# Two-layer graph network on one core: the node normalization between the layers as a seven-step pipeline over three engines, with single-pass transposing turns

## The chip, the cores and the metric
The kernel runs on one core of a Trainium2 chip. The metric is the device time in microseconds, the median of the runs. Engines in the profile: PE is TensorE's matmul, PEld its weight load, DVE is VectorE, ACT is ScalarE, POOL is GpSimd, SP is SyncE. POOL's queue issues the indirect DMAs (gathers).

## The reference, cut to what matters
There are 12,500 nodes with 32 features and 200,000 edges sorted by destination.

```python
h = jnp.maximum(_layernorm(x), 0.0)
x = x + L0(h, src, dst, edge_attr_4, edge_attr_32, W1, b1, W2, b2, si_w0, si_w1)
h = jnp.maximum(_layernorm(x), 0.0)
x = x + (1.0 + eps) * h + segment_sum(h[src], dst)
```
L0 computes 256 weights per edge with a two-stage perceptron from 32 edge features, multiplies them with the gathered row `h[src]` and the four `edge_attr_4` values into a 32-feature message, sums the messages by destination, and adds a product of `h` with two 8x8 matrices.

## The kernel before, in words
Nodes are padded to 12,544: node = 98 x partition + slot, so `x_nm` is 128 partitions x 98 slots x 32 features. `acc_sb` holds sums by destination the other way round: feature in the partition, node along the free dimension.

**Beginning.** DVE and ACT normalize `x`; SP writes the rows to `table_1` in memory. POOL prepares `src_part` (source node / 98) and `key` with passes over 784 elements (98 pairs x 8 tiles). PE turns `h_nm` four slots at a time (L687, a transposing product) and multiplies by the self-interaction matrices (L680); DVE adds the result to `x_nm` (L915).

**Layer one.** Edges are taken in 196 groups of 1024, two per trip of the loop. POOL gathers eight times 128 rows per group (L412) once DVE is through with the products of two groups before. PE makes the edge weights (L705, L718), DVE the messages (L1012 to L1075, its last multiplication of products L1044), ACT scales and makes one-hot rows, PE sums the messages of a group by destination in a window of 128 nodes (L651), DVE adds that to `acc_sb` (L997), rows 0 to 31.

**Seam.** `to_node_major(0)` turns the accumulator: for each slot a product (L663) whose stationary operand is `acc[k][:, s:NODES:SLOTS]`, 128 nodes that are 98 floats apart, with an identity. DVE adds 16 slots at a time to `x_nm` (L1103) and normalizes: mean (L1106), center (L1108), variance (L1116) of ACT's squares, reciprocal (L1119) of ACT's root, scale (L1121), and splits each value into three bf16 parts that sum to it (L1126 to L1133), then adds (1 + eps) h to `x_nm` (L1135). SP writes the split rows to `table_2` chunk by chunk. Meanwhile POOL finishes the keys (L429 to L460) and zeroes rows 0 to 31 of `acc_sb` (L463), since layer two uses rows 0 to 95 of it.

**Layer two.** The other half of the edges is counted in place of being gathered. Per pair of groups POOL gathers 8 x 128 rows of `table_2` (L490), PE counts edges by source part and key (L783), ACT copies the counts out (L605) to `space_nodes` for even pairs and `space_edges` for odd ones, PE multiplies them with `h_split` (L759), and two window sums reach `acc_sb` (L1197, L1203). `space_nodes` also holds `h_nm` and `scratch`, so the first copy waits for the whole normalization (`s_x3`).

**Tail.** `to_node_major(1)` turns and sums three parts with `stack_identity` (three 32x32 identities below each other), DVE adds (L1093), SP stores chunks of 16 slots.

The order of the work is written out by hand in each engine's program; semaphores tie them together. All DVE instructions run in program order, and so do those of each other queue.

## Time and profile before
| what | us |
|---|---|
| median of 3 runs | 3256.06 |
| lowest and highest | 3255.64, 3257.62 |
| the profiled execution | 3260.36 |
| its span | 3258.6 |
| layer one: first gather to last issue | 31.62 to 2036.54 |
| seam: first turning product to first gather of layer two | 2052.85 to 2131.31 |
| tail: first turning product to end | 3208.30 to 3258.6 |

The span runs from the first to the last instruction. In a row of the timeline the first number is the start and the second the time; what stands in brackets is how long the engine was idle before it, and who released it. In a row of groups, busy time and the mean of one instruction stand left of the second bar, idle time before them and the releasers right of it. PE's records overlap, so its pace is read from starts or counts in a window, not from the duration of one.

### The profile page before, as it was taken

The page shows a single profiled execution, that of the slowest core. Times are in us where ns is not written, and L with a number is a line of the kernel's source. Part 1 is how long each engine was busy: PE and PEld are TensorE (multiplying, and loading weights), DVE is VectorE, ACT ScalarE, POOL GpSimd, SP SyncE. Part 2 cuts the span into 40 slices and gives each one's busy share as a digit, 9 for nine tenths or more (in the row PEclk, how much of TensorE's full clock was granted, in tenths as well). Part 3 has the DMA queues.
Part 4 walks back from the last instruction along what each step waited for, and adds up shares of the span by engine and source line. Part 5 has one row for each costly group of instructions (what it writes and reads, how often), then busy time and mean ns, then how long its engine had stood idle before and what let it go on. Part 6 is the DMA issues. An engine that isn't in the chain of part 4 may idle for free.

```text
span 3258.6 us, 77559 instructions
## 1 busy us (share of the span) xinstructions
PE 2567.2 (79%) x21243; PEld 1961.8 (60%) x21244; DVE 2522.3 (77%) x5147; ACT 2116.3 (65%) x4649; POOL 2385.3 (73%) x2393
## 2 busy tenths in 40 slices
PE   5777777777777777777777777668888898988989
PEld 4555555555555555555555555647677777767778
DVE  7888888888888888888888888767676676776762
ACT  4666666666666666666666666068788788888882
POOL 7777777777777777777777777567777777777771
PEclk9999999999999999999999999589999999999997
DMA  3111111111111111111111111011111111111110
GB/s 96 29 27 28 28 28 28 28 28 28 28 28 28 28 28 28 28 28 28 28 28 28 28 28 27 20 28 19 18 18 19 18 19 18 19 18 19 19 19 24
DMA packets 177936, 86.18 MB, mean 26 GB/s; under 512 B 112719, under 2 KB 175504, under 8 KB 177552
## 3 DMA queue, kind: packets, MB, share of 16 engines
q0 software_dynamic: 75264, 45.11, 7.9%
q1 hardware_dynamic: 102642, 40.70, 4.9%
q8 instruction: 15, 0.25, 0.0%
q14 instruction: 15, 0.12, 0.0%
HBM read 79.98 MB, written 5.63 MB: 26 GB/s over the span
## 4 chain that ended last, share of the span: by engine, by line
POOL 35%; issue 27%; DVE 13%; DMA 10%; PE 8%; ACT 3%; POOLq 2%; DVEq 2%; ACTq 1%; SPq 0%
POOL z_split L412 20%; POOL z_split L490 15%; DMA z_split<-table,idx 10%; DVE space_edges L1044 5%; DVE space_edges L1037 3%; PE win_bank L651 3%; ACT space_keys L559 3%; PE banks L663 2%; DVE space_edges L1029 1%; PE last_bank L759 1%; PE banks L783 1%; POOLq L468 1%; DVEq L992 1%; DVEq L950 0%; ACTq L544 0%
## 5 line engine op out<-in xcount | busy, mean ns | idle before, releaser
L412 POOL DMA_INDIRECT z_split<-table,idx x1568 | 1502.3, 958 | 504.6 <-issue 466.0
L490 POOL DMA_INDIRECT z_split<-table,idx x784 | 814.1, 1038 | 268.3 <-issue 233.3
L718 PE MATMUL banks<-w_sb,space_edges 128*128 128x256 f32 x3136 | 761.9, 395 | 265.8 <-DVE space_edges L1044 262.7
L718 PEld LDWEIGHTS banks<-w_sb,space_edges 128*128 128x128 f32 x3136 | 576.7, 193 | 425.1 <-ACT space_edges L536 180.8
L559 ACT ACTIVATE space_keys<-z_split,sh 128x24 f32<-128x24 f32 x1568 | 342.9, 301 | 749.3 <-DMA z_split<-table,idx 749.3
L651 PE MATMUL win_bank<-onehot,space_keys 128*32 128x128 f32 x3136 | 380.8, 275 | 232.7 <-issue 221.6
L783 PE MATMUL banks<-space_keys,is_part 128*128 128x396 bf16 x2352 | 529.1, 334 | 36.2 <-DVE space_keys L1183 29.2
L651 PEld LDWEIGHTS win_bank<-onehot,space_keys 128*32 128x32 f32 x3136 | 327.6, 110 | 321.3 <-issue 320.6
L605 ACT ACTIVATE space_edges<-banks 128x1188 bf16<-128x1188 f32 x392 | 429.4, 1165 | 109.8 <-PE banks L783 109.8
L605 ACT ACTIVATE space_nodes<-banks 128x1188 bf16<-128x1188 f32 x392 | 429.0, 1162 | 100.3 <-PE banks L783 92.4
L544 ACT ACTIVATE space_edges<-neg_iota,neg_loc 128x128 f32<-128x128 f32 x1568 | 477.6, 392 | 0.6 <-DVE fallback_rows L941 0.6
L1037 DVE TENSOR_TENSOR space_edges<-banks,space_keys 128x768 f32<-128x768 f32 x392 | 373.1, 952 | 115.5 <-ACT space_keys L559 115.5
L1055 DVE TENSOR_REDUCE space_keys<-space_edges 128x256 f32<-128x2048 f32 x196 | 445.5, 2273 | 0.0
L1183 DVE TENSOR_SCALAR space_keys<-iota_key,key 128x1188 bf16<-128x1188 f16 x786 | 415.9, 529 | 0.2 <-issue 0.2
L705 PE MATMUL banks<-space_keys,w_sb 128*64 128x256 f32 x1568 | 380.4, 385 | 0.0
L1181 DVE TENSOR_SCALAR is_part<-iota_part,src_part 128x128 bf16<-128x128 f16 x786 | 218.8, 278 | 140.2 <-PE banks L783 114.7
L759 PEld LDWEIGHTS last_bank<-h_split,space_nodes 128*96 128x96 bf16 x4802 | 272.8, 125 | 78.2 <-ACT space_nodes L605 38.1
L759 PEld LDWEIGHTS last_bank<-h_split,space_edges 128*96 128x96 bf16 x4802 | 273.8, 125 | 61.8 <-ACT counted_sb L597 20.0
L759 PE MATMUL last_bank<-h_split,space_nodes 128*96 128x96 bf16 x4802 | 278.8, 208 | 20.1 <-ACT counted_sb L597 19.8
L705 PEld LDWEIGHTS banks<-space_keys,w_sb 128*64 128x64 f32 x1568 | 198.5, 136 | 157.5 <-issue 64.7
L759 PE MATMUL last_bank<-h_split,space_edges 128*96 128x96 bf16 x4802 | 280.9, 209 | 2.8 <-ACT counted_sb L597 1.3
L1044 DVE TENSOR_TENSOR space_edges<-banks,space_keys 128x512 f32<-128x512 f32 x392 | 266.1, 679 | 0.0
(137 smaller groups left out, 2295.8 us busy)
## 6 DMA issues: line engine op xcount, KB each, us to landing
z_split<-table,idx POOLq DMA_INDIRECT x2352
space_keys<-in_edge_t SPq DMA_DIRECT2D x196, 128.0 KB
idx<-in_src SPq DMA_DIRECT2D x294, 4.0 KB
sh<-in_sh SPq DMA_DIRECT2D x196, 16.0 KB
table<-h_split SPq DMA_DIRECT2D x6, 384.0 KB, 2.3
x_nm<-in_x SPq DMA_DIRECT2D x1, 1568.0 KB, 6.4
table<-space_nodes SPq DMA_DIRECT2D x1, 1568.0 KB, 5.1
out_nodes<-x_nm SPq DMA_DIRECT2D x6, 256.0 KB, 2.0
```

What stands on the lines that cost most here:

```text
L412: pool.indirect_dma_start(out=z[j][:, t, :], out_offset=None, in_=table_dram, in_offset=bass.IndirectOffsetOnAxis(ap=idx[j][:, t:t + 1], a ...
L490: pool.indirect_dma_start(out=z_split[u][:, t, :], out_offset=None, in_=table_2, in_offset=bass.IndirectOffsetOnAxis(ap=idx[u][:, t:t + 1] ...
L544: act.activation(distance[:, t, :], neg_iota[:, :], ACT.Abs, scale=-1.0, bias=neg_loc[:, bass.ds(g * TILES + t, 1)]).then_inc(s_distance, 1)
L559: act.activation(z_v[:, t // 4, :, t % 4, :], z[j][:, t, 0:3 * MUL].rearrange("p (m i) -> p m i", m=3), ACT.Copy, scale=sh_sb[j][:, t, 0:1 ...
L605: act.activation(counts[u][:, :, t, :].rearrange("p (b s) n -> p b s n", b=3), counts_ps[t % 2][:, :, 0:BANK_KEYS].rearrange("p b (s n) -> ...
L651: mm = pe.matmul(win_ps[rows_of[k], :], rows[:, t, :], onehot[:, t, :], start=(t == 0), stop=(t == TILES - 1))
L705: mm = pe.matmul(hid_ps[q][0:D_MLP, b * SUB:(b + 1) * SUB], w1_sb[:, 2 * q + b, :], edge_sb[j][:, :], start=True, stop=True)
L718: mm = pe.matmul(w_ps[q][:, t, :], hid[q][:, t * P:(t + 1) * P], w2_sb[:, :], start=True, stop=True)
L759: mm = pe.matmul(counted_ps, counts[1 - u][:, s, :, :].rearrange("p t n -> p (t n)"), h_split[:, s, :], start=(s == 0), stop=(s == SLOTS - 1))
L783: mm = pe.matmul(counts_ps[t % 2][:, b, 0:BANK_KEYS], is_part[b4][:, :], is_key[b4][:, b * BANK_KEYS:(b + 1) * BANK_KEYS], start=True, sto ...
L1037: dve.tensor_tensor(prod_bc[q][:, :, 0:3, :, :].rearrange("p t m o i -> p m t (o i)"), w[:, :, 192:256].unsqueeze(1).broadcast_to([P, 3, 4 ...
L1055: dve.tensor_reduce(sums[:, :, :, :].rearrange("p t c o -> p (t c o)"), products_bc.rearrange("p (n i) -> p n i", i=MUL), AX.X, ALU.add).t ...
```

## The change
- Both turns use `pe.transpose` (one instruction a slot). The first turn writes seven steps (16, 16, 16, 16, 16, 12, 6 slots) to six banks of PSUM and waits only from the seventh on. The last turn puts out all 96 rows, 15 slots at a time over three banks; DVE sums the three parts with reductions (L1149 of the new file) into `total` and adds that.
- Layer one accumulates in rows 96 to 127 of `acc_sb`, layer two in 0 to 95. POOL's memset at the seam and `stack_identity` are gone.
- Normalization: DVE keeps add, mean, center, variance, reciprocal and scale, interleaved over two steps. ACT makes parts 0 and 1 (`high`, `middle`), POOL the two subtractions; the residual additions move into DVE's first pair of layer two.
- POOL's preparation of quotient and key rounds with a constant and needs no correction afterwards; the rest of the key (`key_steps`) and `columns` stand on DVE behind the first four messages of layer one.
- Counts go to `space_edges` first, so ACT's copies of pair 0 do not wait for the residual additions.

The diff, cut to its core:
```diff
+STEPS = [0, 16, 32, 48, 64, 80, 92, SLOTS]
+BANK_SLOTS = 5
+OUT_CHUNK = 3 * BANK_SLOTS
...
-                  for space in (space_nodes, space_edges)]
+                  for space in (space_edges, space_nodes)]
...
-        rows_of = [slice(0, D), slice(0, SPLIT)]
-        acc_sb = sb("acc_sb", [SPLIT, NODES + WIN])
+        rows_of = [slice(SPLIT, P), slice(0, SPLIT)]
+        acc_sb = sb("acc_sb", [P, NODES + WIN])
...
-            pool.wait_ge(s_nm[0], CHUNKS)
-            pool.memset(acc[0], 0.0).then_inc(s_rezero, 1)
-            pool.wait_ge(s_table[1], 16 * CHUNKS)
+            for c, (a, b) in enumerate(zip(STEPS, STEPS[1:])):
+                pool.wait_ge(s_high, c + 1)
+                pool.tensor_tensor(scratch[:, a:b, :], h_nm[:, a:b, :], part[0][:, a:b, :], ALU.subtract)\
+                    .then_inc(s_rest, 1)
+                pool.wait_ge(s_middle, c + 1)
+                pool.tensor_tensor(part[2][:, a:b, :], scratch[:, a:b, :], part[1][:, a:b, :], ALU.subtract)\
+                    .then_inc(s_split, 1)
+            pool.wait_ge(s_table[1], 16 * (len(STEPS) - 1))
...
+            for c in range(n_steps + 2):
+                if 0 <= c - 1 < n_steps:
                     deviation(c - 1)
-            deviation(CHUNKS - 1)
+                if 0 <= c - 2:
+                    middle(c - 2)
+                if c < n_steps:
+                    squares(c)
+                if 0 <= c - 1 < n_steps:
+                    high(c - 1)
...
-            act.wait_ge(s_x3, CHUNKS)
-            counts_out(0, 0)
             act.wait_ge(s_w_mm, 2 * GROUPS)
             act.wait_ge(s_onehot[0], GROUPS)
+            counts_out(0, 0)
+            act.wait_ge(s_x3, n_steps)
+            act.wait_ge(s_split, n_steps)
...
+            def to_node_major():
+
+                for c, (a, b) in enumerate(zip(STEPS, STEPS[1:])):
+                    if c >= 6:
+                        pe.wait_ge(s_nm_add[0], c - 5)
+                    for s in range(a, b):
+                        mm = pe.transpose(nm_ps[c][:, (s - a) * D:(s - a + 1) * D], acc[0][:, s:NODES:SLOTS],
+                                          identity[rows_of[0], rows_of[0]])
+                    mm.then_inc(s_nm[0], 1)
...
+            def key_steps(g):
+
+                dve.wait_ge(s_keys, 2 * g)
+                if g == 0:
...
+                    dve.scalar_tensor_tensor(out=keys, in0=keys, scalar=float(SPAN), in1=offset[:, :],
+                                             op0=ALU.mult, op1=ALU.add).then_inc(s_keys, 1)
...
+                    for n in pieces:
+                        m = min(BANK_SLOTS, b - a - n)
+                        dve.tensor_reduce(
+                            total[:, n:n + m, :],
+                            counts_ps[c % 2][:, n // BANK_SLOTS, 0:m * SPLIT]
+                            .rearrange("p (s r d) -> p s d r", r=PARTS, d=D),
+                            AX.X, ALU.add).then_inc(s_total, 1)
...
+            for c in range(n_steps + 1):
+                if c < n_steps:
+                    add_nm(c)
+                if c >= 1:
+                    variance(c - 1)
+                if c < n_steps:
+                    mean(c)
+                if c >= 1:
+                    inverse(c - 1)
+                if c < n_steps:
+                    center(c)
+                if c >= 1:
+                    scaled(c - 1)
...
+                    if isinstance(i, int) and i == 0 and t < n_steps:
+                        residual(t)
```

DVE at the seam, one chunk of 16 slots before, from the addition of the turned sums on (`banks` is PSUM, `space_nodes` holds `h_nm` and `scratch`):
```order
L1103 TENSOR_TENSOR x_nm<-x_nm,banks 128x512
L1106 TENSOR_REDUCE stat<-x_nm 128x16
L1108 SCALAR_TENSOR_TENSOR space_nodes<-stat,x_nm 128x512
L1116 TENSOR_REDUCE stat<-space_nodes 128x16
L1119 RECIPROCAL stat<-stat 128x16
L1121 SCALAR_TENSOR_TENSOR space_nodes<-space_nodes,stat 128x512
L1126 CAST h_split<-space_nodes 128x16x32
L1128 TENSOR_TENSOR space_nodes<-space_nodes,h_split 128x512
L1131 CAST h_split<-space_nodes 128x16x32
L1133 TENSOR_TENSOR h_split<-space_nodes,h_split 128x16x32
L1135 SCALAR_TENSOR_TENSOR x_nm<-space_nodes,one_plus_eps,x_nm 128x512
```
and one step of it now:
```order
L1165 TENSOR_TENSOR x_nm<-x_nm,banks 128x512
L1182 TENSOR_REDUCE stat<-space_nodes 128x16
L1170 TENSOR_REDUCE stat<-x_nm 128x16
L1187 RECIPROCAL stat<-stat 128x16
L1175 SCALAR_TENSOR_TENSOR space_nodes<-stat,x_nm 128x512
L1192 SCALAR_TENSOR_TENSOR space_nodes<-space_nodes,stat 128x512
```
Five passes have left this stretch, and the remaining ones alternate between step c and step c - 1.

POOL behind the last gather of layer one, now (before, 18 passes over keys and a memset stood here):
```order
L437 TENSOR_TENSOR space_nodes<-space_nodes,h_split 128x512
L440 TENSOR_TENSOR h_split<-space_nodes,h_split 128x16x32
L437 TENSOR_TENSOR space_nodes<-space_nodes,h_split 128x512
L440 TENSOR_TENSOR h_split<-space_nodes,h_split 128x16x32
L437 TENSOR_TENSOR space_nodes<-space_nodes,h_split 128x512
```
The pair stands seven times, and the gathers of layer two follow the last one.

## Rows read from the trace of the kernel before
**Rows 1.** The page, parts 1 and 5 (busy, mean ns | idle, releaser).
```profile
PE 2567.2 (79%) x21243; PEld 1961.8 (60%) x21244; DVE 2522.3 (77%) x5147; ACT 2116.3 (65%) x4649; POOL 2385.3 (73%) x2393
...
L718 PE MATMUL banks<-w_sb,space_edges 128*128 128x256 f32 x3136 | 761.9, 395 | 265.8 <-DVE space_edges L1044 262.7
...
L651 PE MATMUL win_bank<-onehot,space_keys 128*32 128x128 f32 x3136 | 380.8, 275 | 232.7 <-issue 221.6
```
**Rows 2.** Groups, layer one: POOL 59:2037, then DVE 100:2036.
```profile
L412 POOL DMA_INDIRECT z_split<-table,idx x1552 | 1485.0, 957 | 498.0 <-issue 461.4 <-DVE space_edges L1044 36.6
...
L1012 DVE TENSOR_TENSOR space_keys<-z_split,sh 128x192 f32<-128x192 f32 x190 | 81.8, 430 | 201.9 <-DMA z_split<-table,idx 201.9
```
**Rows 3.** Groups of POOL, 2131:3195, layer two.
```profile
L490 POOL DMA_INDIRECT z_split<-table,idx x784 | 814.1, 1038 | 268.3 <-issue 233.3 <-DMA table<-h_split 19.8 <-PE win_bank L651 14.9
```
**Rows 4.** Timeline at the seam: PE, DVE, POOL (start, us, instruction, [idle <-releaser]).
```profile
2052.85 48.01 PE L663 MATMUL banks<-identity,acc_sb 32*128 32x32 f32 x196 [0.47 <-DVE acc_sb L997]
...
2128.75 0.22 DVE L1133 TENSOR_TENSOR h_split<-space_nodes,h_split 128x64 bf16<-128x64 f32 x1
...
2131.31 1.14 POOL L490 DMA_INDIRECT z_split<-table,idx  x1 [19.75 <-DMA table<-h_split]
```
**Rows 5.** Timeline of the tail: PE, then DVE's last addition.
```profile
3208.30 47.88 PE L663 MATMUL banks<-stack_identity,acc_sb 96*128 96x32 f32 x196 [0.60 <-DVE acc_sb L1203]
...
3256.22 0.22 DVE L1093 TENSOR_TENSOR x_nm<-x_nm,banks 128x64 f32<-128x64 f32 x1 [0.29 <-PE banks L663]
```
**Rows 6.** First stage: PE's timeline, then PEld's groups in 36.8:38.5.
```profile
36.85 0.42 PE L687 MATMUL banks<-identity,space_nodes 128*128 128x128 f32 x1
37.06 0.63 PE L680 MATMUL banks<-si_sb,h_t 128*128 128x128 f32 x2
...
L680 PEld LDWEIGHTS banks<-si_sb,h_t 128*128 128x128 f32 x6 | 1.5, 318 | 0.2
L687 PEld LDWEIGHTS banks<-identity,space_nodes 128*128 128x128 f32 x3 | 0.7, 230 | 0.0
```
**Rows 7.** Windows: us, busy (x instructions) by engine, PEclk, DMA share, GB/s.
```profile
2053.00:2056.00 3.00, 3.00 (x13) 3.00 (x14) 2.58 (x6) 0.00 (x0) 0.00 (x0) 0.98 0.02 5
2056.00:2100.00 44.00, 44.00 (x182) 43.95 (x182) 32.44 (x39) 3.34 (x7) 28.86 (x16) 0.51 0.07 27
```
**Rows 8.** Timeline of DVE at the seam.
```profile
2062.31 1.64 DVE L1108 SCALAR_TENSOR_TENSOR space_nodes<-stat,x_nm 128x512 f32<-128x512 f32 x1
...
2102.29 9.55 DVE L1126 CAST h_split<-space_nodes 128x512 bf16<-128x512 f32 x1
...
2116.38 0.68 DVE L1116 TENSOR_REDUCE stat<-space_nodes 128x16 f32<-128x512 f32 x1
2117.43 0.25 DVE L1119 RECIPROCAL stat<-stat 128x16 f32<-128x16 f32 x1 [0.37 <-ACT stat L581]
...
2120.70 0.75 DVE L1135 SCALAR_TENSOR_TENSOR x_nm<-space_nodes,one_plus_eps,x_nm 128x512 f32<-128x512 f32 x1
```
**Rows 9.** Timeline of POOL at the seam.
```profile
2061.56 1.84 POOL L432 TENSOR_TENSOR space_edges<-space_edges 128x784 f32<-128x784 f32 x1 [9.32 <-issue]
...
2100.91 10.65 POOL L463 MEMSET acc_sb<- 32x12672 f32 x1 [8.88 <-PE banks L663]
```
**Rows 10.** Timeline of DVE: a 784-element pass; the first window of layer two.
```profile
2053.28 0.96 DVE L1147 TENSOR_TENSOR of_tile_sb<-table,tile_mask 96x784 f32<-96x784 int32 x1
...
2144.84 0.28 DVE L1197 TENSOR_TENSOR acc_sb<-acc_sb,win_bank 96x128 f32 x1 [9.29 <-PE win_bank L651]
```
**Rows 11.** DMA issues (queue, op, count, KB each, us to landing).
```profile
out_nodes<-x_nm SPq DMA_DIRECT2D x6, 256.0 KB, 2.0
...
out_nodes<-x_nm SPq DMA_DIRECT2D x1, 32.0 KB, 1.7
```
**Rows 12.** Timeline of the beginning: POOL, then DVE.
```profile
59.72 0.94 POOL L412 DMA_INDIRECT z_split<-table,idx  x1 [6.15 <-DVE space_edges L1044]
...
34.84 0.58 DVE L909 COPY stack_identity<-identity 32x32 f32<-32x32 f32 x3
```

More of the change, by code:

```diff
@@ L436, in _ @@
-            pool.drain()
-            pool.tensor_tensor(keys, keys, source, ALU.add)
-            pool.drain()
-            least, within = source, late
-            pool.tensor_scalar(keys, keys, float(SPAN), 1.0, ALU.mult, ALU.add)
-            pool.tensor_copy(end, dst_c[:, :])
-            pool.tensor_copy(by_tile(least), table[:, :, LO_COL:LO_COL + TILES])
-            pool.drain()
-            pool.tensor_tensor(off, end, least, ALU.subtract)
-            pool.drain()
-            pool.tensor_tensor(keys, keys, off, ALU.add)
@@ L1077, in messages, with columns @@
                     sums[:, :, 0:3, :], p_sh[:, :, :, :], ALU.add).then_inc(s_msg, 1)
+            keys = key[:, 0:PAIRS * TILES]
+            in_pairs = lambda ap: ap.rearrange("p (i t) -> p i t", t=TILES)
+            def columns():
+                dve.tensor_scalar(tile_below[:, :], tile_iota[:, :], float(SPAN), None, ALU.is_lt)
+                dve.drain()
+                dve.scalar_tensor_tensor(out=tile_mask[:, :], in0=tile_iota[:, :], scalar=0.0,
+                                         in1=tile_below[:, :], op0=ALU.is_ge, op1=ALU.mult)
+                dve.drain()
+                dve.tensor_tensor(tile_node[:, :], tile_iota[:, :], tile_mask[:, :], ALU.mult)
+                dve.tensor_tensor(of_tile_sb[:, :, :], table[0:SPREAD, :, LO_COL:LO_COL + CTILES],
+                                  tile_mask[:, :].unsqueeze(1).broadcast_to([SPREAD, PAIRS, CTILES]), ALU.mult)
+                dve.drain()
+                dve.tensor_reduce(node_in_tile[:, :], tile_node[:, :], AX.X, ALU.add)
+                dve.tensor_reduce(column[:, :], of_tile_sb[:, :, :], AX.X, ALU.add)
+                dve.drain()
+                dve.scalar_tensor_tensor(out=column[:, :], in0=column[:, :], scalar=node_in_tile[:, :],
+                                         in1=table[0:SPREAD, :, 1], op0=ALU.add, op1=ALU.subtract)\
+                   .then_inc(s_column, 1)
@@ L1081, in _ @@
                 messages(g, g // 2, g % 2, g == 0)
+                key_steps(g)
+            columns()
             with dve.Fori(1, PAIRS // 2) as n:
@@ L1105, in centered, with mean, center @@
+            def mean(c):
+                a, b = steps[c]
                 dve.wait_ge(s_nm_add[0], c + 1)
-                dve.tensor_reduce(stat[:, 0, a:b], x_nm[:, a:b, :], AX.X, ALU.add).then_inc(s_ln, 1)
-                dve.wait_ge(s_ln, 3 + 2 * c + 1)
+                dve.tensor_reduce(stat[:, 0, a:b], x_nm[:, a:b, :], AX.X, ALU.add).then_inc(s_mean, 1)
+            def center(c):
+                a, b = steps[c]
+                dve.wait_ge(s_mean, c + 1)
                 dve.scalar_tensor_tensor(
```

208 lines of the change are left out of this document (96 added, 112 removed).

## The prediction
> **What bounds the kernel now.** I read the page's totals first, then each layer's waits, then the two seams in order of time. The page [rows 1] shows no engine full (PE 79%, DVE 77%, POOL 73%), so the bound has to be found stage by stage. In layer one POOL issues its gathers with nothing but the 0.3 us between two instructions; 1552 of them from 59.72 on take 1485.0 + 498.0 us, 10.2 us per group of eight. DVE in the same stretch waits for the gathered rows, 201.9 us over 190 groups, 1.06 us a group [rows 2]. In layer two POOL's 784 gathers take 814.1 us and 268.3 us idle, 19.8 of that one wait at the seam [rows 3]. So both layers run at POOL's pace, and the diff leaves their loops as they were. What can move is what lies between two gather streams or behind the last one.
>
> The seam [rows 4]: 78.5 us lie between PE's first turning product (2052.85) and the first gather of layer two (2131.31). PE turns for 48.01 us, DVE does all normalization passes and ends its last split at 2128.97, and 2.34 us later POOL starts. The tail: PE turns 47.88 us from 3208.30 on, DVE adds seven chunks, the last at 3256.22, and the last store ends the span at 3258.6 [rows 5].
>
> **The turn.** Before, each slot's product is two instructions with a 128-column strided load; 196 of them take 48.01 us, 0.245 us each. The transposing product is one instruction: in the first stage L687 stands once beside two of L680 [rows 6]. What does one such instruction cost when its load is strided (98 floats between columns)?
> - With dense columns, at the 1.2 GHz level, the transposing one (36.85) has the next product 0.21 us behind it; its load is recorded at 0.230 us, that of a half of L680 at 0.318 [rows 6].
> - The strided turn does not care for the clock: at a granted 0.98 (2.4 GHz) 13 instructions fill 3.0 us, 0.23 each, and at 0.51 (1.2 GHz) 182 fill 44.0 us, 0.242 each [rows 7]. That looks like the reading of memory, column by column, rather than the array.
>
> So upper bound 0.245 us (the read of 128 strided columns is the price, and there is one read in place of two), 24.0 us for 98. Lower bound: 0.245 less the difference of the two dense loads at 1.2 GHz (0.318 - 0.230 = 0.09), rounded down to 0.14 us with 32 moving columns, 13.7 us; with 96 moving columns 64 more at 1.2 GHz, 0.19 us, 18.6 us. I take 0.245, since only a cost in the reading explains that the rows at both clocks agree.
> The Trainium skill ("SBUF — State Buffer", the paragraph on cachelines under the DMA port swizzle) says each read that crosses to a new 16-byte line pays a penalty; here every column is a new line, and by that rule the sum stands at 0.245. Its page "TensorE: Matmul & The Clock Gate" (Terms) calls the transpose mode four times faster for FP32; by that a turn would take 48.0/4 = 12 us, DVE would be the bound at the seam and in the tail, and the time near 3182 us; rival 1 is the same case priced from the rows.
>
> **DVE at the seam.** Per 16 slots DVE now does 11 passes, 0.6 to 0.7 us each [rows 8], and some take far longer: the cast at 2102.29 takes 9.55 us while POOL's memset (2100.91, 10.65 us) runs, and L1108 at 2062.31 takes 1.64 while POOL subtracts [rows 8, 9]. After it, six are left: add, variance, mean, reciprocal, center, scaled. From start to start that is 5 x 0.61 + 0.22 = 3.3 us per 16 slots. ACT's square and root, for which DVE waits 0.37 us per chunk now, lie beside the passes of the other step [rows 8]. PE gives a step in 16 x 0.245 = 3.9 us, so **PE paces the first five steps**: 2052.85 + 80 x 0.245 = 2072.45. Behind it DVE has its iterations for step 4 (3.3), 5 of 12 slots (2.85), 6 of 6 slots (1.95) and the last one (1.3): 9.4 us. Then ACT, POOL, ACT, POOL on 6 slots: 0.3 + 0.55 + 0.3 + 0.55 and four handoffs of 0.1: 2.1 us.
>
> POOL's price: its subtraction of 784 elements takes 1.84 us [rows 9], 2.35 ns each, so 1.3 us on 512; two per step, 16 us in all, beside DVE's passes. In [rows 9] POOL's subtraction starts at 2061.56 and ends at 2063.40; DVE's two-input pass begun at 2062.31 ends at 2063.95, one pass length behind it. Center and scaled are such passes. I charge four of them with a whole POOL instruction behind 2072, 5 us; bounds 0 and 14 x 1.3 = 18 less what PE's pace hides (0.6 x 5 = 3), 15.
> Last split: 2072.45 + 9.4 + 2.1 + 5 = 2089.0. The table's last store and the release of POOL are kept at 2.34 us. First gather at 2091.3 against 2131.31: **-40.0 us**. From there layer two runs as before: PE's counts of pair 0 (2130.05), their evacuation and the gathered rows move with it, and the seven residual passes, 0.75 us each [rows 8], fall where DVE waited 9.29 us for the first window [rows 10]. The columns (L1147 and what stands around it, 3.1 us) and POOL's keys lay beside the turn, so removing them gives nothing there. POOL's memset of 10.65 us ended at 2111.56, before the last split; its worth is the 9.1 us that it held the cast, already inside DVE's end.
>
> **The tail.** PE 98 x 0.245 = 24.0 us. Per chunk of 15 slots DVE reduces 3 x 480 elements and adds 480; a 512-element pass is 0.69 us, so 0.57 + 0.57 + 0.68 + 0.58 = 2.4 us beside PE's 15 x 0.245 = 3.7 us: hidden. Only the last chunk's 1.45 us is open: 3208.3 + 24.0 + 1.45 = 3233.75 against 3256.44, and the last store is larger (128 KB against 32: +0.2, from 2.0 us for 256 KB and 1.7 for 32 [rows 11]): **-22.5 us**. Bounds: 0.19 us gives -28.0; strided PSUM reads that double the reductions (4.2 us a chunk) make DVE the bound, 3.7 + 6 x 4.2 + 2.4 = 31.3 us, -17.
>
> **Beginning and keys.** The three copies L909 (0.58 us [rows 12]) stood ahead of L915, for which PE waited: -0.6 us. POOL's own preparation swaps two casts for two scalings, and one of them can hold DVE's pass L836, as rows 9 show it for others: I set +0.6 (0 to a whole 1.84). Key passes: four of 784 elements on both inputs at 0.96 us (L1147 has that size [rows 10]), a difference 0.96, a scaling 0.5, columns 3.1; 1.95 us behind message 0, 1.95 behind 1, 1.45 behind 2, 3.1 behind 3. Behind message 0 DVE is the one waited for (POOL idle 6.15 us until L1044 [rows 12]), but that wait ends before the first key pass. Walked on from 62.2 us, 8.45 us a message, the products of message 4 stand at 100.6, and POOL would ask for them at 99.6: +1.0, never regained since POOL sets the pace. Together **+1.0 us**, bounds -0.5 (all hidden) and +8 (none of the 8.5 hidden).
>
> **Sum.** 3260.36 (the profiled execution, span 3258.6 and 1.76 around it) - 40.0 - 22.5 + 1.0 = 3198.9; that execution is 4.3 us over the median of 3256.06, so **3194.5 us**.
>
> **Rivals.**
> 1. *The strided load of a transposing product is also cheaper* (0.14 and 0.19 us). For: its dense load is shorter by 0.09 us at 1.2 GHz. Against: rows 7. Then DVE paces the seam: first step 2.2, iterations 2.0 + 4 x 3.3 + 2.85 + 1.95 + 1.3 = 21.3, 2.1 of handoffs, 6 of port waits: 2084.5 for the last split, -44.5; tail -28.0: 3184.1 us.
> 2. *POOL and DVE hold each other throughout.* At 15 us of waits in place of 5, 3204.5 us. For: 1.64 for 0.69, and 9.55 for 0.43. Against: reductions, the add from PSUM (0.68 to 0.69 everywhere) never suffer, and these are half of what is left.
> 3. *Slower.* Layer one's window sums now go to columns 96 to 127 of the array and its accumulator to rows 96 to 127. L651 stands 16 times a group, 380.8/3136 = 0.12 us each [rows 1], 1.9 us. Should the new place keep loads from overlapping products, that becomes about 3.9. PE has 262.7/196 = 1.34 us a group in which it waits for DVE [rows 1], so 0.6 us a group is open, 194 x 0.6 = +116 - 61.5: 3311 us. It decides from 1.34 + 61.5/194 = 1.66 us more per group. Nothing in the trace shows such a dependence; rows 0 to 95 are used in layer two at the usual pace.
>
> **How the numbers follow.** Forecast 0.50, rival 1 0.35, rival 2 0.10, rival 3 0.03, and 0.02 for a change that moves nothing measurable because a new wait eats it. The range 3181 to 3204 takes in rival 1 with 3 us fewer of port waits and keys, and rival 2, with the spread of the key term up to +8 in part; what it leaves out is below 0.2. A measurement here tells 0.2% (6.5 us) from no change. Faster 0.95, within 0.2% 0.02, slower 0.03.
>
> **What would show it.** Right: turns of 24 us at the seam and in the tail, DVE waiting for PE between steps, first gather of layer two some 38.5 us after PE's first turn, groups of 10.2 us in layer one with the steady gap of 1.06 us on DVE. A turn of 14 us and DVE packed is rival 1; center and scaled passes of 1.5 us and more, rival 2; PE without its wait for L1044 and groups above 10.5 us, rival 3. The forecast is wrong if layer two starts its gathers later than 2100, or if POOL idles in front of several groups of layer one.

## The result and the profile after

| what | before | after |
|---|---|---|
| median, us | 3256.84 (3255.64 to 3257.69, 4 runs) | 3173.05 (3169.16 to 3174.74, 4 runs) |
| ratio, 95% interval | | 0.9742 [0.973, 0.9754] |
| the profiled execution, its span | 3260.36, 3258.6 | 3174.14, 3172.4 |
| last window of layer one added | 2052.52 | 2041.23 |
| first turning product to first gather of layer two | 2052.85 to 2131.31: 78.5 | 2041.57 to 2072.90: 31.3 |
| that gather to the first product of the last turn | 1077.0 | 2072.90 to 3151.21: 1078.3 |
| that product to the end of the span | 50.3 | 21.2 |

The kernel is 2.6% faster. The forecast was 3194.5 us, and its range of 3181 to 3204 did not hold the time. The span fell by 86.2 us where the sum had 61.5, and three of its terms are short: layer one ended 11.3 us earlier (forecast: 1.0 later), the seam lost 47.1 us (forecast 40.0), the tail 29.1 (forecast 22.5). Layer two kept its length, +1.3. The profiled pair shows a little more than the medians, which are 83.8 us apart.

The page of the changed kernel, parts 1 and 5, answers to [rows 1] and, with the group of the gathers in layer two, to [rows 3]:
```profile
PE 2501.8 (79%) x21047; PEld 1896.6 (60%) x21048; DVE 2558.5 (81%) x5142; ACT 2123.8 (67%) x4663; POOL 2344.2 (74%) x2388
...
L468 POOL DMA_INDIRECT z_split<-table,idx x784 | 813.6, 1038 | 253.0 <-issue 235.2
L726 PE MATMUL banks<-w_sb,space_edges 128*128 128x256 f32 x3136 | 762.4, 396 | 210.6 <-DVE space_edges L1047 207.8
...
L650 PE MATMUL win_bank<-onehot,space_keys 128*32 128x128 f32 x3136 | 381.7, 275 | 276.1 <-issue 265.6
```
No engine is full here either. The window sums, now in columns and rows 96 to 127, take the 275 ns of before, so rival 3 had nothing behind it. A gather of layer two has its 1038 ns.

The groups of layer one in the changed kernel, POOL in 57:2026 and VectorE in 59:2041, answer to [rows 2]:
```profile
L421 POOL DMA_INDIRECT z_split<-table,idx x1552 | 1471.9, 948 | 500.5 <-issue 466.9 <-DVE space_edges L1047 33.6
...
L1015 DVE TENSOR_TENSOR space_keys<-z_split,sh 128x192 f32<-128x192 f32 x195 | 82.8, 425 | 140.5 <-DMA z_split<-table,idx 140.4
```
The same 1552 gathers take 948 ns each and not 957: 13.1 us less. VectorE waits 140.5 us for the rows (140.4 of them between 100 and 2036 us) where it waited 201.9.

The timeline of the changed kernel at the seam, TensorE, then VectorE's first steps, then POOL, and TensorE's windows over the turn (us, busy (x instructions) by engine, granted clock):
```profile
2041.57 11.81 PE L660 MATMUL banks<-identity,acc_sb 32*128 32x32 f32 x98 [0.50 <-DVE acc_sb L1000]
...
2043.78 0.69 DVE L1165 TENSOR_TENSOR x_nm<-x_nm,banks 128x512 f32<-128x512 f32 x1 [2.26 <-PE banks L660]
...
2045.83 0.68 DVE L1165 TENSOR_TENSOR x_nm<-x_nm,banks 128x512 f32<-128x512 f32 x1
...
2049.13 0.68 DVE L1165 TENSOR_TENSOR x_nm<-x_nm,banks 128x512 f32<-128x512 f32 x1
...
2063.28 1.09 DVE L1175 SCALAR_TENSOR_TENSOR space_nodes<-stat,x_nm 128x192 f32<-128x192 f32 x1
...
2069.48 0.86 POOL L440 TENSOR_TENSOR h_split<-space_nodes,h_split 128x192 bf16<-128x192 f32 x1 [0.47 <-ACT h_split L577]
2072.90 0.95 POOL L468 DMA_INDIRECT z_split<-table,idx  x1 [2.56 <-DMA table<-h_split]
```
```profile
2045.00:2049.00 4.00, 4.00 (x36) 4.00 (x35) 3.87 (x8) 1.29 (x3) 0.00 (x0) 0.50 0.00 0
```
These lines answer to [rows 4, 7, 8, 9]. The turn takes 11.81 us for 98 slots, 0.12 us each, at a granted clock of 0.50 (1.2 GHz) in the window shown. VectorE waits for TensorE once, 2.26 us, and then only in its last, short steps, where ACT is the one waited for (0.26 and 0.37 us); its steps are 3.1 to 3.3 us apart. This is what the prediction gave as the sign of rival 1. POOL's last split ends at 2070.34.

The timeline of the tail in the changed kernel, TensorE, then VectorE, answers to [rows 5]:
```profile
3151.21 4.62 PE L671 MATMUL banks<-identity,acc_sb 96*128 96x96 f32 x30 [0.59 <-DVE acc_sb L1260]
3156.01 5.07 PE L671 MATMUL banks<-identity,acc_sb 96*128 96x96 f32 x30 [0.17 <-DVE x_nm L1155]
...
3158.72 1.79 DVE L1149 TENSOR_REDUCE onehot<-banks 128x160 f32<-128x480 f32 x3 [0.37 <-PE banks L671]
3160.54 0.66 DVE L1155 TENSOR_TENSOR x_nm<-x_nm,onehot 128x480 f32<-128x480 f32 x1
...
3169.81 0.42 DVE L1155 TENSOR_TENSOR x_nm<-x_nm,onehot 128x256 f32<-128x256 f32 x1
```
Two chunks of 15 slots take 5.07 us, 0.17 us a slot. VectorE has 2.4 us per chunk, as forecast, and the two engines are nearly level.

### The profile page after: what moved, and what is told of

Read it like the earlier page. It is cut to its first block, busy times and chain, and to the rows that moved or that the text cites. A ratio compares the mean times of both kernels' runs of the same rounds, so it can differ in the third digit from the quotient of the medians.

```text
span 3172.4 us, 77165 instructions
## 1 busy us (share of the span) xinstructions
PE 2501.8 (79%) x21047; PEld 1896.6 (60%) x21048; DVE 2558.5 (81%) x5142; ACT 2123.8 (67%) x4663; POOL 2344.2 (74%) x2388
## 4 chain that ended last, share of the span: by engine, by line
POOL 36%; issue 28%; DVE 12%; DMA 11%; PE 6%; ACT 3%; POOLq 2%; DVEq 2%; ACTq 1%; SPq 0%
POOL z_split L421 19%; POOL z_split L468 16%; DMA z_split<-table,idx 10%; DVE space_edges L1047 5%; DVE space_edges L1040 4%; PE win_bank L650 3%; ACT space_keys L537 3%; DVE space_edges L1032 1%; POOLq L446 1%; PE banks L726 1%; PE last_bank L767 1%; DVEq L995 1%; DVEq L953 0%; PE banks L791 0%; ACTq L522 0%
## 5 line engine op out<-in xcount | busy, mean ns | idle before, releaser
L468 POOL DMA_INDIRECT z_split<-table,idx x784 | 813.6, 1038 | 253.0 <-issue 235.2
L1240 DVE TENSOR_SCALAR space_keys<-iota_key,key 128x1188 bf16<-128x1188 f16 x786 | 417.1, 531 | 0.1
```

The source lines that it names most:

```text
L468: pool.indirect_dma_start(out=z_split[u][:, t, :], out_offset=None, in_=table_2, in_offset=bass.IndirectOffsetOnAxis(ap=idx[u][:, t:t + 1] ...
```

## The experiments

Two questions are open. **Why is a strided transposing product so cheap, and which part of the change brought what at the seam and in the tail?** And **why did layer one, whose loop the diff leaves alone, end 11.3 us earlier?** The first four runs went with each other on one chip (the kernel before: 3256.91 us there), the next four on another occasion (before: 3260.0), the last four again (before: 3258.41). Times are compared within such a set. Ends of layer one need this above all: its code is the same in five traces of the changed kernel and its variants, and the first turning product behind it stands at 2041.57 to 2045.89 us in them.

**Rows 96 to 127 alone.** The kernel before with layer one's accumulator in the other rows, and so without POOL's memset:
```diff
-        rows_of = [slice(0, D), slice(0, SPLIT)]
-        acc_sb = sb("acc_sb", [SPLIT, NODES + WIN])
+        rows_of = [slice(SPLIT, P), slice(0, SPLIT)]
+        acc_sb = sb("acc_sb", [P, NODES + WIN])
...
-            pool.memset(acc[0], 0.0).then_inc(s_rezero, 1)
```


> The kernel before with layer one's accumulator in rows 96 to 127 of acc_sb and, since nothing is shared then, without POOL's memset at the seam; everything else as before. Theory A (DVE's addition into rows 96 to 127 does not overlap its neighbours, which moves the end of a message, and with it SP's load of sh, by about 0.25 us against POOL's gathers; fewer gathers are lengthened): gathers of layer one fall from a mean of 0.956 to about 0.946 us, the last accumulation of layer one comes 10 to 15 us earlier than 2052.5, and the seam loses up to 9 us by the cast that the memset held: 3232 to 3245 us in all. Rival B (layer one is faster because of the shorter beginning or the keys' work at its start): layer one unchanged within 2 us, only the seam's 5 to 9 us: 3247 to 3252.

3243.26 us, ratio 0.9957 [0.994, 0.9974]. The time and the direction are theory A's, though layer one's end falls short of its 10 to 15 us. The seam is 69.4 us, 9.1 shorter; that is the memset's hold on one of VectorE's casts ([rows 8, 9]), the size that the prediction gave it. Layer one's last gather starts at 2026.35. That is 9.3 us ahead of the kernel before in its first trace (2035.60), and 6.7 us ahead of it in this set (2033.09, in the run of the turn alone below, whose layer one is that of before). The gain comes from nothing but another place in memory. The group of the gathers in this run:
```profile
L412 POOL DMA_INDIRECT z_split<-table,idx x1552 | 1473.9, 950 | 500.5 <-issue 471.3 <-DVE space_edges L1042 29.3
```

**Why would a place matter?** In the traces the operations around the addition into `acc_sb` moved. Before and after, VectorE's end of one message:
```profile
670.75 0.35 DVE L1067 TENSOR_TENSOR space_keys<-space_keys,sh 128x192 f32<-128x192 f32 x1
671.02 0.27 DVE L997 TENSOR_TENSOR acc_sb<-acc_sb,win_bank 32x128 f32 x1
671.22 0.34 DVE L1075 TENSOR_TENSOR space_keys<-space_keys 128x192 f32<-128x192 f32 x1
```
```profile
1001.27 0.35 DVE L1070 TENSOR_TENSOR space_keys<-space_keys,sh 128x192 f32<-128x192 f32 x1
1001.65 0.29 DVE L1000 TENSOR_TENSOR acc_sb<-acc_sb,win_bank 32x128 f32 x1
1001.97 0.36 DVE L1078 TENSOR_TENSOR space_keys<-space_keys 128x192 f32<-128x192 f32 x1
```
From start to start the three take 0.27 + 0.20 us before and 0.38 + 0.32 us after, and the medians over all 195 messages of either kernel are the same within 0.01. The operations of before overlap their neighbours, those of after don't, so the last pass of a message comes 0.24 us later. The Trainium skill has a rule for it ("VectorE: DVE Perf Modes", section on two Vector instructions with no wait between them): an instruction whose first partition lies in another group of 32 than that of the reads or writes before it starts only once all earlier ones have finished. The rows agree, with 0.11 and 0.12 us for the two: after, each starts 0.03 us behind the end of the one ahead.

And here is POOL beside it, first in the kernel before, then in the changed one:
```profile
669.96 0.94 POOL L412 DMA_INDIRECT z_split<-table,idx  x1 [0.30 <-issue]
671.20 1.18 POOL L412 DMA_INDIRECT z_split<-table,idx  x1 [0.30 <-issue]
```
```profile
1001.88 0.94 POOL L421 DMA_INDIRECT z_split<-table,idx  x1 [0.30 <-issue]
```
The gather of 671.20 starts 0.02 us ahead of the pass L1075 (two operands from SBUF) and takes 1.18 us; that of 1001.88 starts 0.09 us ahead of the same pass and takes 0.94. I sorted the gathers between 150 and 1950 us by whether one of two such passes, the message's last or its first product with the gathered rows, was at work at their start or began within 0.04 us (the counts move by some 15 with where exactly that line is drawn):

| kernel | last pass of a message | first product | all other gathers |
|---|---|---|---|
| before | 112, mean 1.05 us | 114, 0.99 us | 1187, 0.944 us |
| after | 13, 0.99 us | 128, 0.98 us | 1280, 0.941 us |

That gave **theory A**: such a pass lengthens a gather that starts into it. The expectations of the first three runs still name another operation, SP's load of `sh`, which is issued about 0.2 us behind the message's last pass. The traces tell the two apart. Of the gathers in which SP issues that load 0.5 to 0.7 us behind their start, those without such a pass at their start take 0.944 us before (26) and 0.943 after (86), and those with one take 1.14 us before (29). The phase between the two engines isn't free, since each message starts when the gathered rows land, so a shift of 0.24 us takes the same pass off the same point in every group. **Theory B**: rows 96 to 127 are themselves what helps. To part them, VectorE gets a spare operation in each message of the kernel before, whose rows stay as they are.

**Pauses by memset.** Two sizes of
```diff
+        pause = sb("pause", [P, 128])
...
+                dve.memset(pause[:, :], 0.0)
```
ahead of the message's last addition, with 128 and 384 elements.


> The kernel before with one more DVE instruction per message, a memset of a spare 128x128 tile ahead of the last addition of the message (about 0.13 us more). Theory A: DVE waits for gathered rows anyway, so the added work is hidden, and SP's load of sh starts that much later in a gather: layer one gets faster by 3 to 12 us although more work is done. Rival B (the rows themselves matter, not the phase): no change within 2 us.

> The same with a 128x384 memset (about 0.4 us more). Theory A: SP's load of sh falls outside the first 0.6 us of a gather, layer one faster by 8 to 15 us; if it lands in the next gather's sensitive part instead, the gain is lost and it is slower by 0 to 10. Rival B: no change within 2 us; a DVE that is the bound would make it slower by up to 0.4 x 194 = 78 us.

3264.64 us, ratio 1.0022 [1.0013, 1.0032], and 3288.05 us, ratio 1.0093 [1.0076, 1.011]. No gain, so both expectations missed. The trace of the long one says why:
```profile
1001.76 0.38 DVE L1074 MEMSET pause<- 128x384 f32 x1
...
1001.97 1.19 POOL L413 DMA_INDIRECT z_split<-table,idx  x1 [0.30 <-issue]
```
The memset lengthens a gather that starts into it as the message's last pass does, the more of it is left the longer: 1.09 us where it began 0.31 us ahead of the gather, 1.19 at 0.21, 1.31 at 0.09, 1.48 where it began 0.08 us behind the gather's start, and 0.94 from 0.14 us on. As a tool for a shift it was ill chosen; as a test of theory A's cause it counts for it, but a plain cost of any added operation would have looked the same.

**A pause by a reduction.** A pass with one operand, of the kind that takes 0.68 us at the seam in [rows 8] while POOL works beside it:
```diff
+        pause = sb("pause", [P, 256])
+        paused = sb("paused", [P, 1])
...
+            dve.memset(pause[:, :], 0.0)
...
+                dve.tensor_reduce(paused[:, :], pause[:, :], AX.X, ALU.add)
```


> The kernel before with one more VectorE operation in each message, a sum over 256 spare elements (one operand from SBUF) before the message's last addition, about 0.27 us of delay and no other change; rows 96 to 127 stay unused. Theory A (in layer one a gather gets longer when a VectorE pass that reads two operands from SBUF is under way at its start, and the later start of that pass takes it off this point): although VectorE does more, the long gathers become fewer, layer one ends 4 to 10 us earlier and the kernel takes 3247 to 3253 us. Theory B (what helped was the use of rows 96 to 127 itself, and any added operation delays): layer one ends at the same time or up to 25 us later, and the kernel takes 3256 us or more.

3248.62 us, ratio 0.9961 [0.995, 0.9973], as theory A had it. An operation more in each of 196 messages, and the kernel is 11 us faster. The last gather of layer one starts at 2027.90, as with the changed kernel's code in the same set (2027.89 and 2028.21), against 2033.25 with that of before. In this run:
```profile
L414 POOL DMA_INDIRECT z_split<-table,idx x1552 | 1475.6, 951 | 500.5 <-issue 473.3 <-DVE space_edges L1047 27.2
```
Of the 70 gathers that start into the reduction 66 take 0.94 us; the other four, at 1.23 to 1.30, are those that the addition behind it reaches less than 0.15 us after their start. Over 0.99 us are 79 of the 1552 gathers, against 137 with layer one as before and 66 and 74 with the changed one in the same set. Theory B is refuted: the shift is what helps, and the rows were one way to get it. Of the 11 us some 5 lie in layer one, and the rest behind it, without a cause that a run has tested.

**The turn alone.** The kernel before with a transposing product in the first turn and nothing else:
```diff
+                        if k == 0:
+                            mm = pe.transpose(nm[:, s % CHUNK, :], acc[k][:, s:NODES:SLOTS], turn)
```


> The kernel before with the first turn alone by the transposing product. Forecast of the prediction (a strided load costs 0.245 us whatever the product): turn 24 us; the trace of the changed kernel says 0.12 us, 12 us if PE never waited. DVE's 11 passes per 16 slots, about 6.8 us, then pace the seam: 2.0 + 6.1 x 6.8 + waits on POOL's keys and memset = 50 to 65 us from the first product to the last split in place of 76, so 10 to 25 us less than before.

3249.92 us (one execution). TensorE's timeline:
```profile
2050.31 7.79 PE L664 MATMUL banks<-identity,acc_sb 32*128 32x32 f32 x64 [0.47 <-DVE acc_sb L1000]
2066.55 2.09 PE L664 MATMUL banks<-identity,acc_sb 32*128 32x32 f32 x16 [8.46 <-DVE x_nm L1106]
```
64 products take 7.79 us, 0.12 each, and then TensorE waits 8.5 us for VectorE. The seam falls from 78.5 to 70.4 us only, less than the 10 to 25 us expected: VectorE's eleven passes pace it, and POOL's key passes and memset still stand beside them (a cast takes 8.06 us beside the memset, at 2093.12).

**The pipeline without the transposing product.** The changed kernel with plain products in both turns:
```diff
-                        mm = pe.transpose(nm_ps[c][:, (s - a) * D:(s - a + 1) * D], acc[0][:, s:NODES:SLOTS],
-                                          identity[rows_of[0], rows_of[0]])
+                        mm = pe.matmul(nm_ps[c][:, (s - a) * D:(s - a + 1) * D], acc[0][:, s:NODES:SLOTS],
+                                       identity[rows_of[0], rows_of[0]], start=True, stop=True)
```


> The changed kernel with both turns by plain FP32 products against an identity (two instructions on TensorE per slot) in place of the transposing product; everything else as in the changed kernel. Theory A (the transposing product is what made the turns cheap, 0.12 us at 1.2 GHz against twice 0.245 us): seam and tail become paced by TensorE, 98 x 0.49 = 48 us each; the seam goes from 31.3 to about 55 us, the tail from 21.2 to about 50 us, the span from 3172.4 to about 3225 us. Theory B (the pipeline over three engines is what brought the time, and the product's form matters little, as the prediction had it with 0.245 us for the transposing one): both ends grow by at most half of that, the span stays under 3198 us.

3235.6 us (one execution). VectorE's timeline now shows the wait for TensorE in each step:
```profile
2061.20 0.69 DVE L1166 TENSOR_TENSOR x_nm<-x_nm,banks 128x512 f32<-128x512 f32 x1 [5.58 <-PE banks L660]
```
The seam takes 59.4 us (2045.39 to 2104.82), the tail 51.7. So of the seam's 47 us the turn alone brings 8 and everything else without it 19: **each was held by the other**, and the remaining 20 come only with both. Of the 19, the run with the rows alone has 9 without any pipeline, from the memset's absence. In the tail all is the product's: without it the tail is 1.4 us longer than before.

**Dense columns.** Both kernels with the turns reading 128 neighbouring columns in place of every 98th, which leaves out the renaming of nodes (the output is that of other nodes):
```diff
-                                          acc[1][:, s:NODES:SLOTS], identity[rows_of[1], rows_of[1]])
+                                          acc[1][:, s * P:(s + 1) * P], identity[rows_of[1], rows_of[1]])
```


> The changed kernel with both turns reading 128 dense columns of the accumulator instead of every 98th column; it leaves out the renaming of nodes, so the output is that of other nodes. Theory A (the transposing product's time at the seam, 0.1205 us, is set by the columns at 1.2 GHz, not by how far apart its operand's columns lie): products at the seam stay at 0.11 to 0.125 us, the seam at 31 us. Theory B (part of it is the strided read): products fall under 0.10 us; in the tail, where they took 0.155 to 0.17 us, they fall by 0.04 us or more.

> The kernel before with both turns reading 128 dense columns instead of every 98th; output is of other nodes. Theory A (the 0.245 us of one of the two plain FP32 instructions is the strided read of the operand, which the transposing product does not pay): it falls under 0.22 us, seam and tail shorter by 2.5 us or more each. Theory B (it is the two passes over 128 columns at the granted clock, whatever the stride): it stays at 0.24 to 0.25 us and the span at 3258 us within 1 us.

3178.98 and 3247.09 us, one execution each. Two windows of the kernel before with dense columns, and one at the seam and two in the tail of the changed one with dense columns:
```profile
2050.50:2053.00 2.50, 2.50 (x23) 2.50 (x23) 2.29 (x5) 0.00 (x0) 0.00 (x0) 0.95 0.04 7
...
2060.00:2070.00 10.00, 10.00 (x49) 10.00 (x48) 7.62 (x9) 0.90 (x2) 9.51 (x7) 0.50 0.00 0
```
```profile
2049.00:2053.00 4.00, 4.00 (x40) 4.00 (x40) 3.87 (x8) 1.16 (x3) 0.00 (x0) 0.50 0.00 0
...
3157.30:3160.00 2.70, 2.68 (x30) 2.50 (x30) 1.22 (x3) 0.00 (x0) 0.00 (x0) 1.00 0.02 6
3166.10:3171.10 5.00, 5.00 (x30) 4.74 (x30) 4.57 (x8) 0.00 (x0) 0.00 (x0) 0.50 0.26 98
```
And the changed kernel's own tail at the high clock, from the run with late keys below:
```profile
3155.00:3158.70 3.70, 3.70 (x30) 3.58 (x30) 1.70 (x3) 0.00 (x0) 0.00 (x0) 1.00 0.02 4
```
And the changed kernel's turn at the seam at both clocks, from its second trace (the changed kernel again, below):
```profile
2045.00:2048.00 3.00, 3.00 (x27) 3.00 (x27) 0.94 (x2) 0.00 (x0) 0.00 (x0) 1.00 0.02 5
2050.00:2056.00 6.00, 6.00 (x54) 6.00 (x53) 6.00 (x12) 3.45 (x7) 2.05 (x2) 0.50 0.01 1
```
A window also counts the instructions at its edges, so the table has the medians from start to start over whole turns, in us per instruction:

| product | columns | 1.2 GHz | 2.4 GHz |
|---|---|---|---|
| one of two plain instructions | dense | 0.213 | 0.112 |
| | every 98th | 0.243 | 0.243 |
| transposing, 32 rows | dense | 0.107 | |
| | every 98th | 0.118 | 0.118 |
| transposing, 96 rows | dense | 0.160 | 0.083 |
| | every 98th | 0.160 | 0.118 |

All strided figures fit **one number: reading 128 strided columns once takes 0.12 us at either clock.** A transposing product pays it once, or, with 96 rows at 1.2 GHz, what it takes with dense columns too (0.160). A plain instruction shows 0.243, twice it, and the two of a slot together four times it. With dense columns at 1.2 GHz a plain instruction also takes twice a transposing one (0.213 and 0.107). That a plain instruction reads its operand twice is my reading of the table; no row shows the two. The expectation of the dense kernel before (under 0.22 us) held, its seam and tail are 3.7 and 8.4 us shorter. That of the changed one lay between the theories: 0.107 us at the seam is a little under theory A's band, in the tail only what ran at 2.4 GHz fell, and the seam (31.1 us) did not, since VectorE sets it.

**Keys late.** The changed kernel with the last key passes and the columns put back behind layer one, now on VectorE:
```diff
-                key_steps(g)
-            columns()
...
+            for g in range(3):
+                key_steps(g)
+            columns()
```
and, beside it, **the changed kernel again** on the same chip, as a measure:


> The changed kernel itself once more, as the measure for the three runs beside it on the same chip. Both theories: within 0.2% of 3173 us, or as far above it as the kernel before stands above 3257 us on this chip; layer one's last gather near 2024 to 2028 us, seam 31.3 us, tail 21.2 us.

> The changed kernel with the remaining key passes and the columns taken out of layer one's first four messages and put on VectorE behind the last window of layer one, ahead of the first addition of the seam. Theory A (early keys cost the one gap of POOL, 2.2 us, and nothing later; late ones stand on the path of VectorE, which is the bound of the seam): layer one ends 1.5 to 2.5 us earlier, the seam is 6 to 7 us longer, the kernel 4 to 5 us slower than the changed one. Theory B (part of the 5.3 to 11 us that layer one gained comes from the early passes, which shift the phase between VectorE and the gathers): layer one ends no earlier or later than in the changed kernel, 6 us or more slower in all.

The changed kernel took 3174.63 us (ratio 0.9743), the one with late keys 3178.51 us, ratio 0.9756 [0.9741, 0.9771]. The intervals overlap, so the segments of the two traces must carry it: the seam is 6.4 us longer (37.75 us against 31.31), as theory A had it, and the spans differ by 3.0. Layer one ends 3.2 us earlier (2041.60 against 2044.84 for the first turning product), but equal code spreads over 4.3 us there, so no more than the missing gap of 2.23 us can be put down to the keys. Theory B's loss of 6 us or more isn't there. The gap that the keys make in POOL's stream stands in the changed kernel as
```profile
100.68 0.94 POOL L421 DMA_INDIRECT z_split<-table,idx  x1 [2.23 <-DVE space_edges L1047]
```

**POOL idle at the seam.** The changed kernel with POOL's two subtractions per step on VectorE:
```diff
-            for c, (a, b) in enumerate(zip(STEPS, STEPS[1:])):
-                pool.wait_ge(s_high, c + 1)
...
+            for c in range(n_steps + 3):
+                if 2 <= c < n_steps + 2:
+                    first_rest(c - 2)
...
+                if 2 <= c < n_steps + 2:
+                    second_rest(c - 2)
```


> The changed kernel with POOL's two subtractions of each of the seven steps put on VectorE, so that POOL does nothing at the seam until the gathers. Theory A (VectorE is the bound of the seam, and two more passes of 0.6 us per step cost more than the port waits that POOL's work brings, about 5 us in all): the seam goes from 31.3 to 35 to 38 us. Theory B (what POOL's work costs VectorE in waits is about what the passes cost there): the seam stays at 30 to 33 us.

The seam is 39.0 us, 7.6 longer and a little over theory A's 35 to 38: VectorE's passes bound it, now with a wait of 0.7 us for ACT in each step, and POOL's share is worth having. Yet the kernel took 3164.4 us, ratio 0.9706 [0.9691, 0.9721], **10 us less than the changed one**, which neither theory had. The gain lies in layer two, from its first gather to the last turn 1061.8 us against 1075.8. The gathers there, in this run and in the changed kernel beside it:
```profile
L461 POOL DMA_INDIRECT z_split<-table,idx x784 | 796.5, 1016 | 306.1 <-issue 234.4 <-DMA table<-h_split 55.5 <-PE win_bank L643 15.2
```
```profile
L468 POOL DMA_INDIRECT z_split<-table,idx x784 | 810.8, 1034 | 253.2 <-issue 231.4 <-PE win_bank L650 18.3 <-DMA table<-h_split 2.6
```
Gathers that start beside no VectorE pass take 0.94 to 0.95 us in both. Between 2100 and 3110 us, 89 gathers of the changed kernel start into the pass that makes one-hot rows (two operands from SBUF) and take 1.21 us in the mean; with POOL idle at the seam they are 51, with 1.15. The pass ahead of it does the same (L1240, one tensor in 16 bits, into `space_keys`): 199 gathers start into it alone and take 1.16 us, against 243 with 1.09. That looks like layer one's mechanism again, with the phase set by where layer two happens to begin. No run moved a pass of layer two by itself, so there it is a reading of two traces, not a test; and the four executions took 3159.8 to 3168.1 us, further apart than most others; the one with the trace is the slowest of them.

**A pause ahead of the first product.** If theory A holds, the 128 gathers of the table that start into the first product can be freed too:
```diff
+        pause = sb("pause", [P, 128])
+        paused = sb("paused", [P, 1])
...
+                dve.tensor_reduce(paused[:, :], pause[:, :], AX.X, ALU.add)
                 dve.tensor_tensor(
                     v_sh[:, :, :, :].rearrange("p t i m -> p t m i"),
```


> The changed kernel with one more VectorE operation in each message, a sum over 128 spare elements (one operand from SBUF, about 0.2 us), between the arrival of the gathered rows and the first product with them. Theory A (a two-operand pass under way at the start of a gather lengthens it; in the changed kernel only the first product, 0.2 to 0.05 us ahead of such a start, still does): the gathers of layer one come to a mean of 0.940 to 0.943 us against 0.946 to 0.948, fewer than 30 of 1552 over 0.99 us, layer one ends 3 to 8 us earlier and the kernel is 3 to 8 us faster than the changed one of the same call. Theory B (the long gathers have another cause, and an operation in the loop from landing to the next gathers costs its own time): layer one ends at the same time or later, by up to 0.2 us for each of 196 groups, 39 us.

3168.59 us, ratio 0.9713 [0.9693, 0.9733], 6 us under the changed kernel in the medians, with intervals that just meet (five executions, four within 3167.46 to 3171.84 and one of 3152.64 that has no profile). The trace is clearer: 11 gathers of 1552 are over 0.99 us where the changed kernel beside it has 63, and layer one ends 5.4 us earlier (2039.42 against 2044.84).
```profile
L423 POOL DMA_INDIRECT z_split<-table,idx x1552 | 1466.8, 945 | 501.8 <-issue 490.3 <-DVE space_edges L1050 11.5
```
Fewer than 30 long gathers and a layer one 3 to 8 us shorter are what theory A said; the mean of 945 ns by the group is above its 940 to 943. In the five traces with the changed kernel's layer one the long gathers are 56 to 74, and none ends that layer as early. Seam (31.3) and tail (20.9) are as they were, layer two is 2.4 us longer.

## Why the prediction was wrong

Its picture of what bounds the kernel held: POOL sets the pace of both layers, layer two moved as a whole, and VectorE's steps are 3.3 us at the seam and 2.4 us in the tail. Point by point:

- **The turn, 0.245 us: the step that failed.** "I take 0.245, since only a cost in the reading explains that the rows at both clocks agree." The first half was right: the strided product is bound by reading. The slip is from there to the price: 0.245 us is the time of one instruction, and the prediction took it as the time of one read, with "one read in place of two". The table shows 0.12 us for a transposing product over the strided columns, a quarter of the 0.49 us that a slot took before: 11.81 us for the first turn and not 24.0. Read as a price per read, that is four reads per slot before and one now. The lower bound, 13.7, was too high as well.
- **What follows at the seam.** VectorE was the bound from the first step and not behind the fifth. Rival 1 had the last split 31.65 us behind the first turning product; it came at 28.8, the forecast at 36.2. Rival 1 charged 6 us of port waits; the passes over their usual length (center 0.82, 0.81, 0.94 and 1.09 us, scaled 1.08) make about 2.2 more than theirs. (The prediction's 2.35 ns an element gives 1.2 us for POOL's 512 and not 1.3; measured are 1.15 us for its first subtraction and up to 1.49 for its second.)
- **The tail.** 29.1 us against 22.5, with 0.15 to 0.17 us a slot in place of 0.245: rival 1's 28.0 within 1.1. Its chunk of 2.4 us was right.
- **Beginning and keys, +1.0.** Measured 11.3 us the other way in the profiled pair, 12.3 off: the largest miss of any term. The parts named there were sound in kind: the third group of gathers starts 2.2 us earlier (57.49 for 59.72; forecast 0.6 earlier and 0.6 later, and 57.9 to 58.9 in four other traces), and POOL has its gap of 2.23 us at message 4, 100.68 (forecast 1.0, by late keys 3.2 us). What was missing is a term: the prediction wrote that the diff leaves the loops as they were and costed layer one's new rows at nothing but in rival 3. From the third group on, the stream of gathers is 9.3 us shorter, and the runs with the rows alone and with the reduction show the cause. How much it is differs between executions: the first turning product stood at 2052.85, 2050.31 and 2050.21 in three with layer one as before, and at 2041.57, 2044.84, 2044.95, 2045.39 and 2045.89 in five with that of the changed kernel. So 11.3 us is the far end, and by the medians of all (83.8 us, of which seam and tail are 76.2) some 8 are left for both layers.
- **The memset** was priced rightly, 9.1 us by its hold on the cast. That what lay beside the turn was worth nothing there, no run tested by itself.
- **Rival 1's chance.** It had the turn's cost nearly right and a chance of 0.35 beside the forecast's 0.50. Its terms add up to 3184.6 (the text has 3184.1), 11 us over the result. In the profiled pair it is short by 2.6 us at the seam, 1.1 in the tail and 12.3 in layer one, and 1.3 the other way in layer two. With seam and tail as measured and the rest as forecast the sum is 3180.9, on the range's lower edge; the 8 us from there to the median are layer one and what else moved. With the measured terms the sum is 3260.36 - 47.1 - 29.1 - 11.3 + 1.3 = 3174.2, the profiled execution's 3174.14.

## What to carry to other kernels

A row that doesn't move with the clock tells what the bound is, not how often it is paid within the row: before a duration becomes a price, ask how many times the work behind it is done in it. When two engines take turns on a stretch, cost each edit alone and both together; here 8 and 19 us made 47. And where one engine issues a steady stream of short operations and another's passes are locked to it, look at where those passes start in the stream: a shift of 0.2 us, by an idle reduction or another place in memory, was worth 5 to 7 us of layer one within a set of runs, and a memset in the same place cost 8 and 31.

## What the runs showed of the hardware

- A gather's issue on POOL takes 0.94 us in layer one, up to 1.2 us when a VectorE pass with two SBUF operands is under way at its start, and up to 1.5 with a VectorE memset of 384 elements there; a reduction there leaves it at 0.94. In layer two gathers that start into a pass with one 16-bit tensor (L1240) take 1.16 us in the mean. The Trainium skill ("SBUF — State Buffer", "Who interferes with whom") infers that a two-operand pass doesn't hold descriptor generation, as it takes only the read side of the shared port. The measurements speak against this for these gathers: 112 of them, with a mean of 1.05 us, before. These gathers also read their row numbers from SBUF (`idx`), and no run separates that reading from the making of descriptors, so which of the two is held stays open.
- A read of 128 fp32 columns 98 apart costs a transposing product 0.118 us at 1.2 and at 2.4 GHz, and a plain instruction 0.243 at both; with dense columns the times nearly halve at the higher clock (0.213 to 0.112, 0.160 to 0.083).
- An addition into rows 96 to 127 between operations that start at row 0 comes 0.11 us later, and its successor another 0.12.
- A plain and a transposing product over the same 32x128 strided operand differ by four in the time of a slot (0.49 and 0.12 us), which is the Trainium skill's figure for FP32 ("TensorE: Matmul & The Clock Gate", Terms); with 96 rows at 1.2 GHz it is three (0.49 and 0.16).
- The granted clock was 0.50 throughout the short turn in the changed kernel's first trace. In four other traces with that turn and in the run of the turn alone it was 1.00 for the first 22 to 28 products, 2.6 to 3.3 us, and 0.50 behind them, at the same 0.118 us. With dense columns, where the products are faster (0.107 us), the seam got no shorter.
